# Another order of the first tile in stage 1, small values of the decay in PSUM, and heads' constants at the stage's end

### What does this kernel compute?

```python
tf = sigmoid(sum(time_emb, axis=-1))                              # one value per batch
decay = exp(-exp(w))[None, :] * (0.5 + 0.5 * tf)                  # per batch and channel
ek  = exp(minimum(k, 30.0));  ekv = ek * v                        # v is k here
nf, df = scan forward  (a = a * decay + ekv_t, b = b * decay + ek_t)
nb, db = scan backward (the same, from the last position)
euk = exp(minimum(u + k, 30.0))
num = nf + nb - ekv + euk * v
den = df + db - ek + euk
out = sigmoid(r) * (num / maximum(den, 1e-08)) * (0.8 + 0.2 * tf)
```

### Which lines change?

ScalarE's exp of the first k goes ahead of its exponential for the condition. GpSimd's first tile runs as cap of k, product, cap of the next k, cap of r. VectorE's `product(0)` goes from ahead of the loop to behind the four `half` steps of tile 0. `small` moves from SBUF to PSUM, and the decay is written a second time, to PSUM, for the squaring. `base` and `dup` are computed by VectorE in the loop's last pass instead of ahead of the loop.

```diff
         gain = sb("gain", [P, B, NC])
         ucol = sb("ucol", [P, NT])
         wcol = sb("wcol", [P, NT])
-        small = sb("small", [P, 32])
         cbcol = sb("cbcol", [P, 1])
         npostc = sb("npostc", [P, NC])
         bqc = sb("bqc", [P, HP])
...
 
         decay = sb("decay", [P, NT])
         decay2 = banks[3][:, 512:512 + NT]
+        small = banks[3][:, 512 + NT:512 + NT + 32]
+        decay_ps = banks[3][:, 512 + NT + 32:512 + 2 * NT + 32]
 
 
         cin = sem("const_in")
         c_id = sem("const_ident")
         c_dve = sem("const_dve")
         c_act = sem("const_act")
+        hc_row, hc_base, hc_dup = sem("head_const_row"), sem("head_const_base"), sem("head_const_dup")
         condb = cut(16384, B * TD)
         cwraw = cut(18432, NC * S)
 
...
             step(nc.vector.memset(tiny[:, 2:4], 1e-6))
             step(nc.vector.memset(cwz[:], 0.0))
             step(nc.vector.memset(sumsq_w[:], 1.0))
-            step(nc.vector.memset(base[0:32, 1:2], 0.25))
-            step(nc.vector.memset(base[32:64, 1:2], 2.0 * T + 0.25))
             dve.wait_ge(cin, 10 * 16)
 
             step(nc.vector.tensor_reduce(small[:, 0:4], condb.rearrange("p (b d) -> p b d", b=B), AXX, ALU.add))
...
             g4 = small[:, 20:24].rearrange("p (b o) -> p b o", o=1).broadcast_to([P, B, NC])
             step(nc.vector.tensor_tensor(decay[:].rearrange("p (b c) -> p b c", b=B),
                                          wcol[:].rearrange("p (b c) -> p b c", b=B), half, ALU.mult))
-            step(nc.vector.tensor_tensor(decay2, decay[:], decay[:], ALU.mult))
+            step(nc.vector.tensor_tensor(decay_ps.rearrange("p (b c) -> p b c", b=B),
+                                         wcol[:].rearrange("p (b c) -> p b c", b=B), half, ALU.mult))
+            step(nc.vector.tensor_tensor(decay2, decay[:], decay_ps, ALU.mult))
             step(nc.vector.tensor_copy(gain[:], g4))
 
-            step(nc.vector.memset(base[64:96, 1:2], 4.0 * T + 0.25))
-            step(nc.vector.memset(base[96:P, 1:2], 6.0 * T + 0.25))
+        def head_constants_dve(dve):
             dve.wait_ge(c_id, 4)
+            for q in range(B):
+                nc.vector.memset(base[32 * q:32 * q + 32, 1:2], 2.0 * T * q + 0.25).then_inc(hc_base, 1)
             quarters = ident[:].rearrange("p (q r) -> p q r", q=Q)
-            step(nc.vector.tensor_reduce(base[:, 0:1], quarters[:, :, S:32], AXXY, ALU.add))
-            step(nc.vector.tensor_tensor(base[:, 0:1], base[:, 0:1], base[:, 1:2], ALU.add))
+            nc.vector.tensor_reduce(base[:, 0:1], quarters[:, :, S:32], AXXY, ALU.add).then_inc(hc_base, 1)
+            dve.wait_ge(hc_base, B + 1)
+            nc.vector.tensor_tensor(base[:, 0:1], base[:, 0:1], base[:, 1:2], ALU.add).then_inc(hc_dup, 1)
             for h in range(2):
-                step(nc.vector.tensor_copy(dup[:, :, h, :], quarters[:, :, 0:S]))
+                nc.vector.tensor_copy(dup[:, :, h, :], quarters[:, :, 0:S]).then_inc(hc_dup, 1)
 
         def constants_act(act):
             act.wait_ge(cin, 10 * 16)
             nc.scalar.activation(wcol[:], wcol[:], ACT.Exp).then_inc(c_act, 1)
             act.wait_ge(c_act, 1)
             nc.scalar.activation(wcol[:], wcol[:], ACT.Exp, scale=-1.0).then_inc(c_act, 1)
-            act.wait_ge(c_dve, 8)
+            act.wait_ge(kc_ok, 1)
+            nc.scalar.activation(ek[0], ek[0], ACT.Exp).then_inc(ek_ok, 1)
+            act.wait_ge(c_dve, 6)
             nc.scalar.activation(small[:, 4:8], small[:, 0:4], ACT.Exp, scale=-1.0).then_inc(c_act, 1)
 
 
...
                         wait(act, s_ok, n + 1)
                         nc.scalar.activation(den[n % 2], den[n % 2], ACT.Exp, scale=-1.0).then_inc(y_ok, 1)
                     if i < NT:
-                        wait(act, kc_ok, i + 1)
-                        nc.scalar.activation(ek[i % 2], ek[i % 2], ACT.Exp).then_inc(ek_ok, 1)
-                        if i == 0:
-                            act.wait_ge(c_dve, 16)
+                        if i > 0:
+                            wait(act, kc_ok, i + 1)
+                            nc.scalar.activation(ek[i % 2], ek[i % 2], ACT.Exp).then_inc(ek_ok, 1)
+                        else:
+                            act.wait_ge(c_dve, 12)
                             act.wait_ge(c_id, 4)
                         wait(act, num_ok, i - 1)
                         nc.scalar.activation(diag[i % 2], ident[:], ACT.Copy, scale=decay[:, i:i + 1])\
...
                     nc.vector.scalar_tensor_tensor(euv[n % 2], eu[n % 2], EXP_CAP, kbuf[n % 2], ALU.min, ALU.mult)\
                         .then_inc(euv_ok, 1)
 
-                product(0)
                 for n in range(NT + 1):
                     p = n % 2
                     if n < NT:
...
                         half(g, ekv, d, prev_ok, od, ev)
                         half(gfk, ek[p], d, prek_ok, ev, od)
                         half(g, ekv, d, prev_ok, ev, od)
+                        if n == 0:
+                            product(0)
                         wait(dve, prek_ok, 2 * n + 1)
                         forward(gfk, d2, gfk_ok)
                         wait(dve, prek_ok, 2 * n + 2)
...
                         forward(g, d2, gfv_ok)
                     if n + 1 < NT:
                         product(n + 1)
+                    if n == NT:
+                        head_constants_dve(dve)
                     if n > 0:
                         wait(dve, y_ok, n)
                         wait(dve, num_ok, n)
...
             @block.gpsimd
             def _(pool):
                 constants_pool(pool)
-                for i in range(NT + 2):
+                def cap_k(i, p):
+                    wait(pool, k_in[p], (i // 2 + 1) * 16)
+                    wait(pool, prek_ok, 2 * (i - 1))
+                    wait(pool, ekv_ok, i - 1)
+                    nc.gpsimd.tensor_scalar(ek[p], kbuf[p], EXP_MAX, None, ALU.min).then_inc(kc_ok, 1)
+
+                def cap_r(i, p):
+                    r = rbuf[i % 3]
+                    wait(pool, er_raw, i + 1)
+                    nc.gpsimd.tensor_scalar(r, r, ER_CAP, None, ALU.min).then_inc(er_ok, 1)
+
+                def product_k(i, p):
+                    wait(pool, ek_ok, i + 1)
+                    wait(pool, prev_ok, 2 * i)
+                    nc.gpsimd.tensor_tensor(ekv, ek[p], kbuf[p], ALU.mult).then_inc(ekv_ok, 1)
+
+                cap_k(0, 0)
+                product_k(0, 0)
+                cap_k(1, 1)
+                cap_r(0, 0)
+                for i in range(1, NT + 2):
                     p = i % 2
-                    if i < NT:
-                        wait(pool, k_in[p], (i // 2 + 1) * 16)
-                        wait(pool, prek_ok, 2 * (i - 1))
-                        wait(pool, ekv_ok, i - 1)
-                        nc.gpsimd.tensor_scalar(ek[p], kbuf[p], EXP_MAX, None, ALU.min).then_inc(kc_ok, 1)
+                    if 1 < i < NT:
+                        cap_k(i, p)
                     if i > 1:
                         n = i - 2
                         wait(pool, l1_ok, n + 1)
...
                         wait(pool, prek_ok, 2 * min(i, NT))
                         nc.gpsimd.tensor_tensor(den[n % 2], den[n % 2], rbuf[n % 3], ALU.add).then_inc(s_ok, 1)
                     if i < NT:
-                        r = rbuf[i % 3]
-                        wait(pool, er_raw, i + 1)
-                        nc.gpsimd.tensor_scalar(r, r, ER_CAP, None, ALU.min).then_inc(er_ok, 1)
-                        wait(pool, ek_ok, i + 1)
-                        wait(pool, prev_ok, 2 * i)
-                        nc.gpsimd.tensor_tensor(ekv, ek[p], kbuf[p], ALU.mult).then_inc(ekv_ok, 1)
+                        cap_r(i, p)
+                        product_k(i, p)
 
             @block.tensor
             def _(pe):
```

### What did one profiled run look like?

One profiled execution on the slowest core, in us unless ns is written; L12 is line 12 of the kernel. 1 busy time (PEld: TensorE's weight loads), 2 busy tenths in 40 slices (PEclk: granted clock), 3 DMA queues, 4 the chain that ended last, 5 costly groups with the idle time before them and its releaser, 6 DMA issues. The chain is left out here.

```text
span 1087.8 us, 14736 instructions
## 1 busy us (share of the span) xinstructions
PE 1017.6 (94%) x4984; PEld 574.4 (53%) x4984; DVE 724.1 (67%) x1004; ACT 574.7 (53%) x960; POOL 458.6 (42%) x214
## 2 busy tenths in 40 slices
PE   2999999999999888999999999997988999999995
PEld 0444444444444334466666666664344666666663
DVE  5999999999999532245555555553423366666664
ACT  3788988888888601235555555555111223333323
POOL 7899999999999310001111111111100033333333
PEclk9999999999999999999999999998898999999998
DMA  4456565656564769835566575646586566868664
GB/s 144 150 178 209 172 215 168 220 163 219 165 217 149 270 233 374 286 130 181 178 231 207 191 246 181 232 155 246 201 338 244 189 216 238 286 229 294 220 228 154
DMA packets 124412, 232.54 MB, mean 214 GB/s; under 512 B 8096, under 2 KB 82976, under 8 KB 122048
## 3 DMA queue, kind: packets, MB, share of 16 engines
q1 hardware_dynamic: 122560, 221.27, 59.1%
q10 hardware_dynamic: 1152, 8.39, 2.2%
q0 software_dynamic: 640, 2.10, 0.7%
HBM read 139.45 MB, written 92.28 MB: 213 GB/s over the span
## 5 line engine op out<-in xcount | busy, mean ns | idle before, releaser
L1032 PE MATMUL bank<-work 128*128 128x256 f32 (+1 forms) x1024 | 244.4, 382 | 3.4 <-DMA work<-x0T_scratch 1.8
L1061 PE MATMUL bank<-work 128*128 128x512 f32 (+1 forms) x512 | 230.3, 592 | 2.1 <-ACT work L1163 1.3
L1032 PEld LDWEIGHTS bank<-work 128*128 128x128 f32 x1024 | 187.2, 190 | 40.5 <-issue 20.6
L1223 POOL TENSOR_TENSOR work<-work 128x1024 f32<-128x1024 f32 x32 | 75.5, 2360 | 236.5 <-DVE work L1145 236.5
L1213 POOL COPY xres<-work 128x1024 f32<-128x1024 f32 x32 | 33.4, 1043 | 328.1 <-DVE work L1145 328.1
L455 PE MATMUL bank<-work,ident 128*128 128x512 f32 x256 | 126.9, 619 | 23.8 <-DVE work L370 22.5
L1061 PEld LDWEIGHTS bank<-work 128*128 128x128 f32 x512 | 97.1, 190 | 97.6 <-issue 91.8
L1096 DVE TENSOR_TENSOR work<-bank,sbias 128x256 f32<-128x256 f32 x64 | 27.2, 424 | 168.4 <-PE bank L1032 168.4
L440 POOL TENSOR_TENSOR work<-work 128x1024 f32<-128x1024 f32 x32 | 85.2, 2662 | 23.7 <-ACT work L355 8.2
L455 PE MATMUL bank<-work 128*128 128x511 f32 x192 | 91.4, 599 | 0.0
L434 POOL TENSOR_SCALAR work<-work 128x1024 f32<-128x1024 f32 x32 | 89.1, 2784 | 3.8 <-DMA work<-in_kT 1.2
(11 more groups left out here) (158 smaller groups left out, 1566.8 us busy)
## 6 DMA issues: line engine op xcount, KB each, us to landing
work<-in_kT SPq DMA_DIRECT2D x32, 512.0 KB, 3.4
work<-in_xT SPq DMA_DIRECT2D x32, 512.0 KB, 3.9
x0T_scratch<-work SPq DMA_DIRECT2D x32, 512.0 KB, 3.2
x_natural_scratch<-xres SPq DMA_DIRECT2D x32, 512.0 KB, 5.1
work<-x0T_scratch SPq DMA_DIRECT2D x32, 512.0 KB, 4.4
x_natural_scratch<-work SPq DMA_DIRECT2D x32, 512.0 KB, 3.1
x1T_scratch<-work SPq DMA_DIRECT2D x32, 512.0 KB, 2.8
work<-x1T_scratch SPq DMA_DIRECT2D x32, 512.0 KB, 4.9
```

What stands on the lines that cost most here:

```text
L1032: last = nc.tensor.matmul(ps_s[p], xTb[p][:, c, :], Amat[:, i, :, c * 32:c * 32 + 32], start=(c == 0), stop=(c == NC - 1))
L1061: last = nc.tensor.matmul(ps_o[:, cols], attT[:, k * P:(k + 1) * P], Bmat[k][:, i, cols], start=(k == 0), stop=(k == 1), skip_group_check= ...
L1223: nc.gpsimd.tensor_tensor(x1s[p], x1s[p], xo[p], ALU.add).then_inc(fin, 1)
```

### How long did it take before?

| | us |
|---|---|
| time, median of 3 runs | 1086.61 |
| lowest, highest run | 1082.34, 1092.57 |
| the profiled execution, its own time | 1089.83 |
| its span in the profile | 1087.8 |
| busy: PE, DVE, POOL, ACT | 1017.6, 724.1, 458.6, 574.7 |
| stretch 4.0 to 21.4: busy PE, DVE, POOL, ACT | 0.00, 11.43, 13.23, 7.70 |
| stretch 21.4 to 28.0: busy PE, DVE, POOL, ACT | 6.53, 3.33, 6.51, 0.57 |
| stretch 28.0 to 34.3: busy PE, DVE, POOL, ACT | 5.31, 6.10, 3.03, 4.28 |
| stretch 45.2 to 56.2: busy PE, DVE, POOL, ACT | 10.97, 11.00, 10.60, 9.54 |

### What did the forecast say?

The prediction took the filling of stage 1, where engines wait in turn up to the first denominator, to set the end: 4.8 us earlier less 1.2 is net 3.5, so 1086.6 less 3.5 is 1083.1 us, range 1077.5 to 1089.0.

### What happened to the run time?

The edit hardly moved the run time (-0.38%).

The changed kernel takes 1081.78 us, the median of 22 runs, beside 1086.37 us for 22 runs of the kernel before. The ratio is 0.9962, with a 95% interval of 0.9945 to 0.9979: by this ratio 4.1 us less (2.3 to 6.0 of 1086.37). One of the 22 runs of the changed kernel took 2130.35 us; it counts as slow, and the ratio leaves it out. The forecast was 1083.1 us. The profiled execution took 1082.7 us, with a span of 1080.7.

What follows compares the result with a forecast made beforehand.

Steps and rivals of the forecast that it cites:

- The sum: Filling of stage 1: GpSimd's product 4.8 us earlier, less 1.2 for VectorE's own product behind the steps, net 3.5 us.
- A shift of the first tile moves the whole stage: Stage 1: tiles follow 10.96 us apart with engines nearly full, so moving the first tile moves the stage and the end.
- The heads' constants cost nothing in the drain: End of stage 1: these constants, under 2 us, fit into VectorE's wait of 6.06 us and cost nothing.
- The gain is the order's alone: First tile: the earlier product gives the gain; the decay comes only 0.2 us later, about 10.6, still ahead of the product's end.
- the hold beside GpSimd: Strongest way to the other side: GpSimd's memory use holds up VectorE's small operations and steps, the gain goes, 1089 us.
- TensorE's first sum: Between VectorE's scans and the first denominator: no change of length was counted; the net 3.5 us runs up to that denominator.

### Why was the prediction right, and which steps were not?

The main cause: in the first tile GpSimd's product of exp(k) and k ends at 11.10 us instead of 16.23, VectorE no longer waits for it, TensorE's first sum starts 3.57 us earlier (17.90 instead of 21.47), and the whole of stage 1 follows. This needs two parts of the change at once. With the order of ScalarE and GpSimd put back alone, TensorE started at 22.26 us and the ratio to the kernel before was 0.9999 (0.9980 to 1.0019). With the new order alone, the small values in SBUF and the heads' constants ahead of the tiles, it started at 22.21 and the ratio was 1.0001 (0.9979 to 1.0023). The whole change measured 0.9962 (0.9945 to 0.9979). The first denominator, named below, is VectorE's sum for tile 0 behind TensorE's first sum.

- **The sum.** The prediction took 4.8 us of an earlier product, less 1.2 us for VectorE's own product that leaves the wait: 3.5 us (3.55 before rounding). GpSimd's product ends 5.1 us earlier (it takes 2.35 us, not 2.69), but VectorE can't use all of it: the first of its four steps, which needs only exp(k), starts at 10.64 behind the constants and ends at 11.65, so VectorE's own work now sets the pace. The four steps take 3.78 us and end at 14.42, where the sum had them at 14.3. VectorE's product (1.21 us) and the scans stand behind them as it said, and TensorE starts 3.57 us earlier. Right in its net.
- **A shift of the first tile moves the whole stage.** Right: in eight kernels whose first denominator starts anywhere from 23.75 to 33.72 us, the stage's last `x0T` follows 345.67 to 345.82 us later.
- **The heads' constants cost nothing in the drain.** Right: in the drain, VectorE's last pass of the stage, they take 1.07 us, and 5.04 us of the wait remain. With them put back ahead of the tiles, and nothing else, TensorE started 0.72 us later (18.62), so with the early product the move is needed for about 0.7 us of the gain. The prediction gave it no worth.
- **The gain is the order's alone.** This step failed. The prediction took the small operations of the decay at the durations of the kernel before and let the decay come 0.2 us later, with no part for their move to PSUM; it named the hold beside GpSimd only as a way in which the time might end on the other side. In the kernel before GpSimd was idle while they ran (6.93 to 10.80 us); the new order puts its product on top of them. With the small values back in SBUF alone, one operation on 128x4 values took 2.24 us instead of 0.17, a second 0.87, the copy of the gain 1.04, and TensorE started at 22.06 us, behind the 21.47 of the kernel before. In PSUM these operations of VectorE kept 0.17 to 0.20 us. The forecast's size was right because the change had both parts; for the small operations, which the prediction took as unhurt for no reason that it gave, that was luck.
- **TensorE's first sum.** The prediction moved it with its length unchanged. It took 6.73 us before and 5.85 after, so the denominator came 4.45 us earlier and not 3.57. TensorE had done nothing ahead of this sum. Its weight loads start at 0.34 us each and fall to 0.19 in the middle of it, at 27.57 us before and 22.26 after. The trace's first record of the granted clock begins there too, at 27.6 and 22.2 us, at the full level, 2.4 GHz; for the time ahead of it there is no record, so a value of 1.00 in a view of that stretch is no reading, and that the loads of 0.34 us ran at the lower level is likely but not shown. With small matmuls put ahead of the sum, 20 us of them or more, the record begins at 6.5 or 8.1 us, long before the sum, which then took 3.63 us, at 0.19 from its first load. The start of the sum doesn't fix its length: with the small values in SBUF it began at 22.06 us and took 6.48, with the order alone it began at 22.21 and took 5.49. So the 0.88 us is a matter of where in the sum the rate rose, and can't be put down to the change; it may belong to these two executions. What sets the moment was not shown. The Trainium skill's page "TensorE: Matmul & The Clock Gate", section "Part 1: The HAM clock gate (the "warmup" mystery)", says that the number of matmuls at the lower clock varies between runs of one kernel. The six first sums of 5.32 to 6.73 us fit this, though they are of six kernels and no two executions of one were compared.

Nothing here settles whether the time gained is 3.6 us or more, since its interval is 2.3 to 6.0 us and runs of the kernel before scatter from 1079.7 to 1092.57 us.

### What carries over to other kernels?

When you move work into another engine's idle time, look at what runs there already and lay the two beside each other: here an order that was worth 3.57 us of TensorE's start was worth nothing until the small operations of VectorE left SBUF, because they now ran beside GpSimd and one of them took 2.24 us instead of 0.17. Small values that VectorE alone (or with ScalarE) computes can live in PSUM for that. And work that lies in a wait costs time once the wait is taken away: the heads' constants stood ahead of a wait of 2.23 us before, and put back into the changed kernel they made TensorE start 0.72 us later.

### What did the runs show of the hardware?

- VectorE's `tensor_scalar` and copy with input and output in SBUF stood still beside GpSimd: 2.24 us instead of 0.17 beside a product (GpSimd's `tensor_tensor` of 128x1024 values; the operation ended 0.03 us behind it), and a copy of 1.04 us instead of 0.19 beside a cap (GpSimd's `tensor_scalar` of as many; the copy ended 0.04 us behind it). Beside the product of the changed kernel, with input and output in PSUM, or the input alone for the copy, they took 0.17 and 0.19 us. The Trainium skill's page "SBUF — State Buffer", section "SBUF: two separate sides", says that VectorE and GpSimd share one pair of ports by an exclusive lock, which a VectorE operation needs in a 2-port mode; these rows agree as far as the hold goes, but don't show the mode of an operation.
- The hold is not always to the end of GpSimd's operation: beside a cap recorded from 11.38 to 14.14 us, one `tensor_scalar` was held until 12.44, the next, at 12.48, took 0.17, and a `tensor_tensor` of two SBUF inputs at 12.68 took 0.19. The Trainium skill's page "SBUF — State Buffer", section "SBUF: two separate sides", states the lock for the whole instruction, and also for two SBUF inputs; for this cap the measurement differs, as far as GpSimd's recorded spans can be trusted.
- The first-step operations, on two SBUF inputs, were held for a part of GpSimd's work and not slowed throughout: the four of the changed kernel took 1.01, 1.52, 0.74 and 0.74 us. The first ran into the product's end; the second started at 11.57, just behind the cap (11.49 to 14.27); the last two ran beside the same cap at the 0.75 us that they take with GpSimd idle.
